# The state scan in two pairs of batches, with a new order of work and part of the first LayerNorm on GpSimd

**Trace summary.** How to read it: one execution, slowest core, us unless ns; L and a number is a source line. 1 busy time by engine, 2 the same in 40 slices (tenths; PEclk the granted TensorE clock), 3 DMA queues, 4 the chain that set the end, 5 groups by cost and what they waited for, 6 DMA issues and landing times.

```text
span 209.6 us, 4048 instructions
## 1 busy us (share of the span) xinstructions
PE 163.4 (78%) x1430; PEld 118.8 (57%) x1430; DVE 138.1 (66%) x434; ACT 108.8 (52%) x238; POOL 95.0 (45%) x106
## 2 busy tenths in 40 slices
PE   0857691997796996799999997630489599999994
PEld 0532450562453476456987784200249498999994
DVE  3599899939859046752899996768695653332162
ACT  2377859478939531025378998821333355542100
POOL 4584999036420300080499996000577854424200
PEclk9995597699999997559999999996557999999999
DMA  5978800000000000000012111200014456400073
GB/s 152 367 195 248 257 6 0 0 3 0 2 0 0 3 0 0 0 2 3 0 50 92 65 50 68 86 0 0 21 46 151 135 148 181 131 0 3 3 267 136
DMA packets 12195, 15.04 MB, mean 72 GB/s; under 512 B 2192, under 2 KB 9104, under 8 KB 12176
## 3 DMA queue, kind: packets, MB, share of 16 engines
q1 hardware_dynamic: 11664, 13.75, 20.1%
q0 software_dynamic: 512, 1.05, 2.0%
HBM read 10.59 MB, written 4.19 MB: 71 GB/s over the span
## 4 chain that ended last, share of the span: by engine, by line
PE 51%; DVE 23%; POOL 10%; issue 5%; DMA 4%; ACT 4%; SPq 1%; POOLq 0%; DVEq 0%; ACTq 0%
PE duo L995 8%; PE duo L810 7%; POOL gate_z L457 6%; DVE conv L1096 5%; PE duo L1014 5%; PE bank L913 5%; PE duo L798 4%; PE duo L980 4%; PE duo L899 3%; DMA xs<-in_x 3%; PE duo L885 3%; PE bank L995 3%; DVE st L1068 2%; DVE conv L1098 2%; PE bank L824 2%
## 5 line engine op out<-in xcount | busy, mean ns | idle before, releaser
L377 POOL TENSOR_TENSOR rstd<-var,minus_half 128x8 f32<-128x8 f32 (+1 forms) x16 | 21.5, 1343 | 25.4 <-DVE var L1076 15.2
L1096 DVE SCALAR_TENSOR_TENSOR conv<-duo,vec,conv 128x896 f32<-128x896 f32 (+2 forms) x24 | 24.3, 1013 | 6.7 <-ACT conv L560 6.2
L457 POOL DMA_INDIRECT gate_z<-norm_rows,slot_row x16 | 17.5, 1091 | 22.4 <-DVE slot_row L1286 17.8
L810 PE MATMUL duo<-xn_t,win_t 128*128 128x512 f32 x32 | 19.3, 733 | 8.5 <-DVE conv L1098 8.5
L1014 PE MATMUL duo<-gate_z,experts 128*128 128x128 f32 x128 | 17.7, 298 | 0.7 <-issue 0.7
L412 POOL TENSOR_TENSOR hs<-hs,gates 128x512 f32<-128x512 f32 x8 | 10.2, 1274 | 17.3 <-DVE y L1199 17.3
L1014 PEld LDWEIGHTS duo<-gate_z,experts 128*128 128x128 f32 x128 | 16.6, 211 | 1.9 <-issue 1.9
L995 PE MATMUL duo<-gate_z,conv 128*128 128x128 bf16 x288 | 16.9, 219 | 0.0
L995 PEld LDWEIGHTS duo<-gate_z,conv 128*128 128x128 bf16 x288 | 16.3, 98 | 0.2 <-issue 0.2
L798 PE MATMUL duo<-xn_t,win_t 128*128 128x512 f32 x32 | 16.2, 632 | 0.0
L913 PE MATMUL bank<-wout_g,y 128*128 128x128 f32 x128 | 16.2, 280 | 0.0
(11 more groups left out here) (205 smaller groups left out, 350.3 us busy)
## 6 DMA issues: line engine op xcount, KB each, us to landing
experts<-in_w SPq DMA_DIRECT2D x48, 128.0 KB, 3.0
norm_rows<-xhat SPq DMA_DIRECT2D x8, 256.0 KB, 2.0
out<-hs SPq DMA_DIRECT2D x7, 256.0 KB, 2.5
xs<-in_x SPq DMA_DIRECT2D x3, 512.0 KB, 7.1
xs<-in_x SPq DMA_DIRECT2D x2, 256.0 KB, 3.5
y<-in_w_mod SPq DMA_DIRECT2D x1, 384.0 KB, 4.1
win_t<-in_w_in_t SPq DMA_DIRECT2D x1, 256.0 KB, 7.3
gate_z<-norm_rows,slot_row POOLq DMA_INDIRECT x16, 3.0
```

The lines of the kernel that those rows point to most:

```text
L377: ins = pool.tensor_tensor(r, var[:, kind, b, j0:j0 + n], minus_half[:, 0:n], ALU.pow)
L457: pool.indirect_dma_start(out=picked[:, t // B, t % B, :], out_offset=None, in_=norm_rows, in_offset=bass.IndirectOffsetOnAxis(ap=slot_row ...
L810: ins = pe.matmul(dest[:, hf * W:(hf + 1) * W], win_t[:, INNER + m * P:INNER + (m + 1) * P], xn_t[:, b % 2, hf * HALF:(hf + 1) * HALF, :], ...
L1096: dve.scalar_tensor_tensor(out=acc[:, s * CH:], in0=src[:, 0:far], scalar=tap, in1=acc[:, s * CH:], op0=ALU.mult, op1=ALU.add)
```

**Timings so far.**

- median of 3 runs: 210.44 us (210.26 to 211.51)
- the profiled execution: 211.4 us, span of its trace 209.6 us
- busy: PE, DVE, ACT, POOL: 163.4, 138.1, 108.8, 95.0 us
- granted TensorE clock, mean: 0.886 of full speed
- granted clock 60 to 75, 75 to 95, 95 to 113 us: 1.00, 0.67, 0.99

**Computes.**

```python
def attn(x, gamma, beta, W_in, conv_w, conv_b, W_out, A, Bm, Cm):
    xn = layernorm(x, gamma, beta)                    # second LayerNorm
    x_part, z = split(einsum('bld,ed->ble', xn, W_in), 2)
    x_conv = silu(causal_depthwise_conv(x_part, conv_w, conv_b))   # 4 taps
    def step(state, (u_t, xc_t, z_t)):
        state = state @ A.T + u_t @ Bm.T
        return state, (xc_t + state @ Cm) * sigmoid(z_t)
    y = scan(step, 0, (x_part, x_conv, z))
    return x + einsum('bld,di->bld', y, W_out)

# x: 4 batches x 1024 tokens x 128, inner width 256, 16 states
sa, ca, ga, sb, cb, gb = modulation(silu(c) @ wmod)
ga, gb = at_least_a_quarter(ga), at_least_a_quarter(gb)
h = layernorm(x) * (1 + ca) + sa                      # first LayerNorm
x = x + ga * attn(h, ...)
h = layernorm(x) * (1 + cb) + sb
x = x + gb * ffn(h, ...)      # 16 experts, each takes its 32 best of a batch's tokens
```

**Modification.** The scan's seven products are computed for two batches at a time. The first pair's (p = 0) lie between the parts of batch 2, with its taps between them on VectorE; of the second pair (p = 1) the first lies between the two z parts of batch 3 and the others in the first four turns of the loop, where the z parts stood. The carries all go to one bank, the last z parts move ahead of the loop, and units 0 to 3 share one output bank. TensorE, ScalarE and VectorE get other orders: the second LayerNorm of a batch goes ahead of the next batch's first one, the transposes ahead of both z parts, the power products one batch earlier, the gate's floor and the gated output weights later. For batches 2 and 3 ScalarE normalises only the first half for the first LayerNorm, and GpSimd does the second half itself, just ahead of modulating it. GpSimd computes the first two residual bases (gate times h plus x) ahead of the scan's end.

```diff
-        sc_bank, out_bank, tr3_bank, router_bank = bank[2:6], bank[6:8], bank[0], bank[1]
+        sc_bank, tr3_bank, router_bank = bank[2:6], bank[0], bank[1]
+        out_bank = [bank[6]] * HALF + [bank[7], bank[6]] * (HALF // 2)
         router_bank = [router_bank] * (UNITS - 3) + [sc_bank[0], sc_bank[1], sc_bank[2]]
-        tr3_bank = [tr3_bank] * (UNITS - 2) + [out_bank[0], tr3_bank]
+        tr3_bank = [tr3_bank] * (UNITS - 2) + [out_bank[UNITS - 2], tr3_bank]
         logit_bank, other_bank = bank[5], bank[6]
         y_pair = y[:, :, :, :].rearrange("p a m t -> p a (m t)").rearrange(
...
@@ -399,8 +402,14 @@
                 pool.wait_ge(mod_ready, b + 1)
                 for hf in range(1 if b == 0 else 2):
-                    pool.wait_ge(xhat_ready, H_READY[b][hf])
                     tiles = slice(hf * HALF, (hf + 1) * HALF)
+                    if b >= 2 and hf == 1:
+                        for j in range(HALF, STEPS):
+                            ins = pool.tensor_scalar(xhat[:, j, :], xs[:, b, j, :], neg_mean[:, 0, b, j:j + 1],
+                                                     rstd[:, 0, b, j:j + 1], ALU.add, ALU.mult)
+                        order.after(ins)
+                    else:
+                        pool.wait_ge(xhat_ready, XHAT_READY[b][hf])
                     order.after(pool.tensor_tensor(hs[:, b, tiles], xhat[:, tiles, :], per_row(scale_a, b, HALF),
                                                    ALU.mult))
                     pool.tensor_tensor(hs[:, b, tiles], hs[:, b, tiles], per_row(shift_a, b, HALF), ALU.add
...
                 b, tiles = n // 2, slice((n % 2) * HALF, (n % 2 + 1) * HALF)
+                pool.wait_ge(xn_ready, n + 1)
                 order.after(pool.tensor_tensor(hs[:, b, tiles], hs[:, b, tiles], per_row(gates, b, HALF), ALU.mult))
...
                 if b + 1 < B:
                     modulated(b + 1)
+            pool.wait_ge(gates_ready, 1)
+            base(0)
+            base(1)
             pool.wait_ge(xz_mm, 2 * M * (B - 1))
             pool.iota(token_of[:, :, :], pattern=[[1, STEPS], [STEPS, CH]], base=0, channel_multiplier=0,
...
-            pool.wait_ge(xn_ready, 2 * B)
-            pool.wait_ge(gates_ready, 1)
-            pool.wait_ge(state_ready, 1)
-            base(0)
-            base(1)
             for n in range(UNITS):
                 third_power(n)
...
-                    if b in (1, 2):
-                        power_step(b, m)
-                    if b + 2 < B:
-                        first_norm(b + 2, m)
+                    if b < 2:
+                        power_step(b + 1, m)
                 if b + 1 < B:
                     second_norm(b + 1)
-                    gate_part(b, 0)
-                    if b >= 1:
-                        power_step(b, 2)
+                if b < 2:
+                    power_step(b + 1, 2)
+                    first_norm(b + 2, 0)
+                if b + 1 < B:
                     transposed(b + 1)
-                    gate_part(b, 1)
-                    if b == 2:
-                        act.wait_ge(pow_mm, 12)
-                        act.activation(last_pad[:, :, PAD:], small_bank[:, 0:2 * (P + S)].rearrange(
-                            "p (r t) -> p r t", r=2), ACT.Copy).then_inc(pow_ready, 1)
+                if b == 1:
+                    act.wait_ge(pow_mm, 12)
+                    act.activation(last_pad[:, :, PAD:], small_bank[:, 0:2 * (P + S)].rearrange(
+                        "p (r t) -> p r t", r=2), ACT.Copy).then_inc(pow_ready, 1)
+                for m in range(M):
+                    gate_part(b, m)
             seed(0)
             seed(1)
-            gate_part(B - 1, 0)
             def third_norm(k):
@@ -621,8 +628,6 @@
             for n in range(1, UNITS + 4):
                 if n + 1 < UNITS:
                     seed(n + 1)
-                if n == 1:
-                    gate_part(B - 1, 1)
                 if 0 <= n - 2 < UNITS - 1:
                     third_norm(n - 2)
                 if 0 <= n - 3 < UNITS - 1:
...
-            c2 = small_bank[0:S, 128:128 + 16 * B].rearrange("p (b C) -> p b C", b=B)
-            c1 = tr_bank[0][0:S, :].rearrange("p (b C) -> p b C", b=B)
-
-            def scan_product(k):
-
-
-                pe.wait_ge(scan_step, k + 1)
+            c2 = small_bank[0:S, 128:128 + 16 * PAIR].rearrange("p (b C) -> p b C", b=PAIR)
+            c1 = small_bank[0:S, PAIR * CH:].rearrange("p (b C) -> p b C", b=PAIR)
...
+            def scan_product(p, k):
+
+                pair = slice(PAIR * p, PAIR * (p + 1))
+                pe.wait_ge(scan_step, 7 * p + k + 1)
...
-                        ins = pe.matmul(small_bank[:, 0:B * 16], last_pad[:, 0, PAD - S * i:PAD - S * i + P],
-                                        y1v[:, :, :, i], start=(i == 0), stop=(i == STEPS - 1))
+                        ins = pe.matmul(small_bank[:, 0:PAIR * 16], last_pad[:, 0, PAD - S * i:PAD - S * i + P],
+                                        y1v[:, pair, :, i], start=(i == 0), stop=(i == STEPS - 1))
...
-                                        ident[:, S * i:S * (i + 1)], y3[:, :, 0:n], start=True, stop=True)
+                                        ident[:, S * i:S * (i + 1)], y3[:, pair, 0:n], start=True, stop=True)
...
                 else:
-                    ins = pe.matmul(tr_bank[1][:, :], powers[:, 0, S:], carry1[:, :, :].rearrange("p b C -> p (b C)"),
-                                    start=True, stop=True)
+                    ins = pe.matmul(small_bank[:, 0:PAIR * CH], powers[:, 0, S:],
+                                    carry1[:, pair, :].rearrange("p b C -> p (b C)"), start=True, stop=True)
                 ins.then_inc(scan_mm, 1)
...
+            rows_over(0)
+            for b in range(B):
+                if b == 2:
+                    scan_product(0, 0)
+                x_part(b, 0)
+                if b < 2:
+                    power_product(b + 1, 0)
+                elif b == 2:
+                    scan_product(0, 1)
                 x_part(b, 1)
-                if b in (1, 2):
-                    power_product(b, 1)
+                if b < 2:
+                    power_product(b + 1, 1)
+                elif b == 2:
+                    scan_product(0, 2)
+                    scan_product(0, 3)
+                scan_rows(b)
+                if b < 2:
+                    power_product(b + 1, 2)
+                elif b == 2:
+                    scan_product(0, 4)
                 if b + 1 < B:
-                    z_part(b, 0)
-                    if b >= 1:
-                        power_product(b, 2)
                     rows_over(b + 1)
-                    z_part(b, 1)
-                if b == 2:
+                if b == 1:
                     pe.wait_ge(pow_ready, 12)
                     pe.wait_ge(const_ready, 7)
                     for r in (1, 2):
                         ins = pe.matmul(small_bank[:, (r - 1) * (P + S):r * (P + S)], select_last[:, :],
                                         powers[:, r, :], start=True, stop=True)
                     ins.then_inc(pow_mm, 1)
-            for k in range(7):
-                scan_product(k)
+                elif b == 2:
+                    scan_product(0, 5)
+                z_part(b, 0)
+                if b == 2:
+                    scan_product(0, 6)
+                elif b == B - 1:
+                    scan_product(1, 0)
+                z_part(b, 1)
...
-                if n == 0:
-                    pe.wait_ge(state_ready, 1)
+                if n % (2 * PAIR) == 0:
+                    pe.wait_ge(state_ready, n // (2 * PAIR) + 1)
...
+                if 1 <= k1 < HALF:
+                    pe.wait_ge(x1_ready, k1)
+                elif k1 > HALF:
                     pe.wait_ge(x1_ready, k1 - 1)
                 for k in range(HALF):
                     for m in range(M):
-                        ins = pe.matmul(out_bank[k1 % 2][:, k * D:(k + 1) * D],
+                        ins = pe.matmul(out_bank[k1][:, k * D:(k + 1) * D],
...
                     states_out(n)
-                if n < M:
-                    z_part(B - 1, n)
+                if n < HALF:
+                    scan_product(1, (1, 2, 4, 5)[n])
                 if 1 <= n <= UNITS:
                     project(n - 1)
+                if n == 1:
+                    scan_product(1, 3)
                 if 0 <= n - 3 < UNITS:
                     normalised(n - 3)
+                if n == HALF - 1:
+                    scan_product(1, 6)
                 if n >= 4:
                     router(n - 4)
...
             dve.tensor_tensor(hs[:, 0, second], hs[:, 0, second],
                               shift_a[:, 0, :].unsqueeze(1).to_broadcast([P, HALF, D]), ALU.add
                               ).then_inc(h0_ready, 1)
+            def second_moments(b):
+
+                order.after(tile_moments(1, lambda j: hs[:, b, j, :], st2, b))
+                mean_variance(1, st2, b)
+
```

(195 more changed lines are left out.)

**Predicted.** The prediction took a chain of taps, z matmuls, tanh and next x matmuls, not one full engine, as the bound between 29 and 90 us; +4 us, less half a microsecond for shorter carry products, gave 214.0 us, range 207.5 to 218.5.

**Outcome.** Slower: a run takes 4.3% more time than it did.

The kernel took 219.78 us (median of 4 runs, 218.73 to 223.04) against 210.35 us before (209.46 to 211.51): slower, by a ratio of 1.0428 with a 95% interval of 1.0355 to 1.0502. The traced execution took 219.73 us, with a span of 217.9 us. Executions of one and the same kernel differ by some microseconds here, and those well above its fastest one are left out of the ratios.

What follows compares the result with a forecast made beforehand.

Steps and rivals of the forecast that it cites:

- Ahead of the loop: Before the unit loop: batch 3's taps, without the scan behind them, end near 91.2 us instead of 90.7.
- The taps of batch 1: VectorE waits for h, ready near 43.6 us, then does moments and gates; taps start near 47.8 instead of 45.85.
- GpSimd's four tiles: GpSimd normalises four tiles between its two rounds of multiplying and adding; 1.5 us allowed.
- Batch 3 was to begin 8 us later: In batch 2 the first scan product (2 us) delays the x matmuls and round trips stretch the taps; batch 3 begins 8 us later.
- the first pair's steps: In batch 2 the scan's round trips stretch VectorE's taps by 5 us.
- the price of the loop: In the unit loop second-pair products replace z matmuls and unit 4 waits for the last carry; TensorE about 4 us late.
- 5 us of second-pair products: In the unit loop these products on TensorE replace the removed z matmuls.
- the wait for the last carry: The y of unit 4 waits for the carry, behind unit 2's moments: 112.7 us instead of 110.52.
- 4 us late: TensorE, with the fourth output projection behind unit 4's y, is about 4 us late and stays so.
- Its sum: Whole kernel: +4 us, less half a microsecond for shorter carry products, giving 214.0 us.

**Why the prediction was right in direction and wrong in size.**

The kernel was forecast to become slower, 214.0 us with a range of 207.5 to 218.5; it took 219.78 us, against 210.35 before.

**Ahead of the loop the forecast came within about 2 us.** The chain of a batch's convolution taps, its z matmuls, their tanh and the next batch's x matmuls was walked through with durations of the old trace. The taps of batch 1 were put at 47.8 us and stood at 47.22 (45.85 before), because ScalarE's normalising of batch 2 waits behind the second LayerNorm of batch 1 and GpSimd's four tiles took 1.75 us. Batch 3 was to begin 8 us later; its taps began 5.8 us later than before (81.20 against 75.43). They were to end near 91.2 and ended at 90.02 (90.74 before). In part the errors cancelled: the first pair's steps stretched the taps of batch 2 by 3.7 us (8.5 to 12.1) and not by 5, while the z matmuls of batch 1 took 6.2 us at half clock, which the forecast did not have, where eight at full take 3.9.

Batch 3's taps took 8.8 instead of 15.3 us. So the serial scan, 14 us from its first copy to its last addition, had cost only some 6.5 us beyond the taps that ran between its steps, and the first pair's place in batch 2, the late normalising and the orders took 5.8 of that back (4.2 of it were there when batch 2's convolution began, at 62.79 against 58.64). The loop over units, taken here from its first states_out (TensorE's product of a unit's states), then starts 2.3 us later than before (91.86 against 89.53). In the trace the first silu for it stands on ScalarE behind the tanh of the last z, which now lies ahead of the loop; no run tests this.

**The step that failed is the price of the loop.** The forecast put 5 us of second-pair products in the place of the z matmuls, saw the wait for the last carry, and had TensorE 4 us late from the fourth output projection (project) on. Its sum had no term for half clock in the loop, and none for a later start of the loop. Measured, the fourth projection was 8.0 us late (115.76 against 107.81) and the fifth 9.0 us (121.95 against 112.95): 2.3 from the loop's start and 6.7 from its length up to the fifth projection, 30.1 us instead of 23.4. Of the 6.7, half clock makes 4.6 and the wait for the carry 2.15, as follows.

**The main cause is the second pair's chain in the loop, and about two thirds of the loop's extra length is half clock.** With that chain alone left out the kernel took 212.64 us, 7.1 of the 9.4 us less, and the loop 19.9 us; up to the first gather of rows for the experts its trace has nothing left of the loss (148.23 us, before the change 148.65, after it 157.32). The changed kernel's trace grants 0.50 from 92.3 to 102.5 us and from 113.75 to 119.5. Six entries of TensorE in these stretches can be set beside the same work at full clock: two states_out of 2.08 us (1.16), one of 1.71, two projections of 3.49 and 3.78 (2.05) and a 4-column product of 3.58 (1.84). The excess is 0.92 + 0.92 + 0.55 + 1.44 + 1.73 + 1.74, or 7.3 us. The loop before had 2.7 us of the same kind, a states_out of 2.08 and z matmuls of 3.78 (1.98 at full clock), so 4.6 us are new. One execution of a variant with two matmuls that nobody reads ahead of the loop had the clock at full from 92 us on (0.98, then 1.00), and the identical loop took 22.6 us there: 7.5 us less, and no longer than before the change.

**Why the clock falls where it does is not shown.** Each of the two stretches follows a wait of about 2.2 us, the first for ScalarE ahead of the loop, the second for the carry. But in the execution just named the same 2.15 us wait for the carry was followed by a clock of 1.00. With the chain left out the clock fell all the same behind the 2.2 us ahead of the loop (0.50 from 93 to 99 us): the chain's products run in the first stretch, they do not bring it.

The Trainium skill, "TensorE: Matmul & The Clock Gate", in the section "HAM oscillation — how this bites in real kernels", describes a loop whose bursts of matmuls are divided by waits and which falls back to the lower clock each time. The changed kernel's trace agrees, with the two stretches at 0.50; the execution with 1.00 behind the same wait does not. The waits there are for DMA, those here for ScalarE and VectorE.

**The wait for the carry was seen, and the half clock behind it was not.** The states_out that needs the second pair's last carry stood in TensorE's queue ahead of the fourth projection, which was ready. With the projection issued first, one trace shows TensorE working from 111.63, at full clock, and the fifth projection 4.5 us earlier. The median fell by 2.2 us only, to 217.55, and its interval overlaps that of the changed kernel, so the times alone do not show the gain. Of the stretch from 111.60 to 119.54, 2.15 us are the wait and 2.65 the half clock behind it.

**Undoing GpSimd's share alone gains nothing.** With ScalarE normalising both halves again, everything else kept, the kernel took 220.26 us, no less than 219.78, though in its trace the loop starts 1.3 us earlier (90.53).

**What stays open.** With the first pair's seven products left out of batch 2 the kernel took 220.73 us, so its cost does not show in the time. In the trace, counted from the taps of batch 0, the last z of batch 2 comes 4.8 us earlier without them and the loop starts 2.0 us earlier, with more half clock between and behind (0.60 from 73 to 77 us, 0.51 from 87 to 103); that the clock is why nothing was gained is not shown. No edit set the clock at will: the two unread matmuls ran mostly at half clock themselves in one trace, behind which it stood at full, and in another the clock fell some 4 us behind them. So the 7.5 us for the clock rest on one trace in which it happened to stay up, beside the sum of the six entries. The new orders and the one output bank for units 0 to 3 were not tested alone. The bank can have cost TensorE little: it is shown busy 19.12 of the 19.30 us from 92.3 to 111.6.

**What to carry to other kernels.**

A serial chain with other work between its steps costs only what it adds to that work: here 14 us of scan had cost about 6.5. Before moving a chain into a loop, look which in-order queue its last step will block, and issue whatever is ready ahead of that wait. And price TensorE's entries in and behind the new place at the half-clock rows of the old trace as well as at the full ones, as the upper end of the range: here half clock was 4.6 of the 9.0 us by which the fifth projection came late, and the sum had nothing for it. Before comparing start times of two traces, see whether they agree at a point ahead of the edit.

**What the runs showed of the hardware that was not expected.**

Behind a wait of 2.2 us the clock stood at half for 10.2 us, through which TensorE is shown busy without a break (10.20 of 10.20 us). Behind a wait of 2.15 us in another execution it stayed at full (1.00 from 110.53 to 120 us). And one program varied with it: four executions of the variant without the first pair's chain took 218.43, 220.38, 221.07 and 221.67 us at mean clocks of 0.866, 0.844, 0.844 and 0.837. The kernel before shows no such order (209.37 us at 0.893, 211.54 at 0.910).
